# Merged feed-forward of a three-layer tower: all four relus of a batch on ScalarE instead of two on ScalarE and two on VectorE

**Trace summary.** How to read it: one execution, slowest core, us unless ns; L and a number is a source line. 1 busy time by engine, 2 the same in 40 slices (tenths; PEclk the granted TensorE clock), 3 DMA queues, 4 the chain that set the end, 5 groups by cost and what they waited for, 6 DMA issues and landing times. The chain is left out here.

```text
span 302.5 us, 6182 instructions
## 1 busy us (share of the span) xinstructions
PE 268.0 (89%) x1814; PEld 242.0 (80%) x1814; DVE 245.3 (81%) x755; ACT 150.7 (50%) x419; POOL 167.4 (55%) x240
## 2 busy tenths in 40 slices
PE   5999999969999995278899999998999899999981
PEld 4899999957787873166789998887999899888881
DVE  1898888966578686458899998887779679999995
ACT  2165455652656446367689997643001544444410
POOL 0532236022857746653655553338879577777752
PEclk9999999997999999559999999999979999999997
DMA  7993000000000000000000000000000001111111
GB/s 209 388 437 155 2 1 0 3 0 2 0 0 1 2 2 0 0 0 2 1 0 4 0 4 0 3 1 2 0 2 0 2 0 35 38 35 37 36 55 52
DMA packets 6559, 11.44 MB, mean 38 GB/s; under 512 B 504, under 2 KB 5240, under 8 KB 6144
## 3 DMA queue, kind: packets, MB, share of 16 engines
q1 hardware_dynamic: 6528, 11.06, 10.1%
HBM read 8.96 MB, written 2.10 MB: 37 GB/s over the span
## 5 line engine op out<-in xcount | busy, mean ns | idle before, releaser
L1199 POOL TENSOR_SCALAR onehot<-z_all,res 128x256 fp32r<-128x256 int32 x16 | 14.8, 926 | 33.0 <-PE bank L465 25.8
L717 PE MATMUL bank<-w2m,z_all 128*128 128x128 f32 x256 | 31.2, 275 | 0.6 <-DVE z_all L1154 0.6
L717 PEld LDWEIGHTS bank<-w2m,z_all 128*128 128x128 f32 x256 | 29.9, 192 | 0.8 <-issue 0.8
L1238 POOL TENSOR_TENSOR hid_lo<-hid_act,hid_hi 128x512 fp32r<-128x512 f32 x16 | 20.7, 1296 | 17.4 <-ACT hid_hi L772 16.8
L848 ACT ACTIVATE z_all<-bank,b1m 128x256 f32<-128x256 f32 x32 | 13.4, 470 | 31.9 <-PE bank L707 31.9
L705 PE MATMUL bank<-w_hi,x_hi 128*128 128x256 f32 x64 | 19.5, 305 | 3.8 <-POOL x_lo L1300 3.0
L1300 POOL TENSOR_TENSOR x_lo<-w1m,x_hi 128x512 fp32r<-128x512 f32 x16 | 20.9, 1307 | 0.0
L984 DVE TENSOR_SCALAR hid_hi<-bank,nbvec 128x512 fp32r<-128x512 f32 x16 | 12.0, 747 | 10.2 <-PE bank L545 9.4
L746 ACT ACTIVATE probT<-bank 128x512 f32<-128x512 f32 x16 | 9.6, 597 | 19.5 <-PE bank L483 19.5
L738 ACT ACTIVATE prob<-bank,nmax 128x256 f32<-128x256 f32 x32 | 14.8, 471 | 7.4 <-DVE nmax L908 7.3
L642 PE MATMUL bank<-gdiag,tv 128*128 128x128 f32 x128 | 17.4, 294 | 1.2 <-DVE gdiag L1103 1.2
(11 more groups left out here) (229 smaller groups left out, 954.9 us busy)
## 6 DMA issues: line engine op xcount, KB each, us to landing
tv<-in_tv_W SPq DMA_DIRECT2D x2, 2048.0 KB, 18.0
out<-prob SPq DMA_DIRECT2D x16, 128.0 KB, 1.8
z_all<-in_x SPq DMA_DIRECT2D x1, 1024.0 KB, 9.2
later_in<-in_later SPq DMA_DIRECT2D x1, 647.0 KB
z_all<-in_x SPq DMA_DIRECT2D x2, 256.0 KB, 5.6
z_all<-in_x SPq DMA_DIRECT2D x1, 512.0 KB, 7.1
res<-in_ffn SPq DMA_DIRECT2D x1, 512.0 KB, 10.1
res<-in_tables SPq DMA_DIRECT2D x1, 261.5 KB, 2.9
```

The source lines that it names most:

```text
L717: mm = pe.matmul(o_b[u][:, k * P:(k + 1) * P], hid2[:, u, f, k * P:(k + 1) * P], w2m[:, b, f, :], start=(f == 0), stop=(f == FCH - 1))
L1238: pool.tensor_tensor(hid_lo[:, f, :], hid_act[:, k, :], hid_hi[:, f, :].bitcast(F32), ALU.subtract).then_inc(lo_pool, 1)
```

**Timings so far.**

- time, median of 3 (lowest to highest): 306.18 us (306.12 to 306.27)
- the profiled execution: its time, its span: 304.25 us, 302.5 us
- busy share of the span: TensorE, VectorE, ScalarE, GpSimd: 89%, 81%, 50%, 55%
- VectorE relu, L1154, 128x256, 32 times: 13.5 us, 461 ns each
- ScalarE relu, L848, 128x256, 32 times: 13.4 us, 470 ns each
- ScalarE rounding, L841 and L842, 16 times each: 416 and 622 ns each
- 264 to 272 us: busy TensorE, VectorE, ScalarE, GpSimd: 7.40, 8.00, 3.34, 6.22 us
- granted TensorE clock from 232 to 296 us: 1.00

**Reference program.**

```python
x = layernorm(h)
W1m = W1 + einsum('be,efd->bfd', g, tv_W1)      # 16 x 512 x 128
W2m = W2 + einsum('be,edf->bdf', g, tv_W2)      # 16 x 128 x 512
hid = relu(einsum('bsd,bfd->bsf', x, W1m) + b1m[:, None, :])
out = einsum('bsf,bdf->bsd', hid, W2m) + b2m[:, None, :]
res = x + out
return h + (res - mean(res)) * rsqrt(var(res) + 1e-5) * lng + lnb
```

**Modification.** VectorE's relu stage goes, with its semaphore `relu2_dve`. ScalarE's relu stage runs over all four quarters, the first two after the first bank of the batch is done, the others after the second, and counts four on `relu2_act` for each batch. In `project_out` TensorE no longer waits for all relus of the batch ahead of the first product; it waits for each quarter ahead of the first product that reads it. The bias column is named by a plain slice, as the loops are unrolled.

```diff
             def hidden(b, u):
                 after(pe, split_ready, b + 1)
                 for f in range(FCH):
-                    after(pe, (relu2_act, relu2_dve)[f // 2], 2 * (b - 1))
+                    after(pe, relu2_act, 4 * (b - 1) - (2 if f < 2 else 0))
@@
             def project_out(b, u):
                 after(pe, res_ready, b - 1)
-                after(pe, relu2_act, 2 * (b + 1))
-                after(pe, relu2_dve, 2 * (b + 1))
                 for k in range(2):
                     for f in range(FCH):
+                        if k == 0:
+                            after(pe, relu2_act, 4 * b + f + 1)
                         mm = pe.matmul(o_b[u][:, k * P:(k + 1) * P], hid2[:, u, f, k * P:(k + 1) * P],
@@
             def relu_d(b, u):
-                for f in range(2):
-                    after(act, hid2_ready, 2 * b + 1)
-                    after(act, out_ready, b - 1)
-                    act.activation(hid2[:, u, f, :], bank[2 * u][:, f * T:(f + 1) * T], ACT.Relu,
-                                   bias=b1m[:, f, bass.ds(b, 1)]).then_inc(relu2_act, 1)
+                after(act, out_ready, b - 1)
+                for f in range(FCH):
+                    after(act, hid2_ready, 2 * b + 1 + f // 2)
+                    act.activation(hid2[:, u, f, :], bank[2 * u + f // 2][:, f % 2 * T:(f % 2 + 1) * T], ACT.Relu,
+                                   bias=b1m[:, f, b:b + 1]).then_inc(relu2_act, 1)
@@
-            def relu_d(b, u):
-                for f in range(2, 4):
-                    after(dve, hid2_ready, 2 * b + 2)
-                    after(dve, out_ready, b - 1)
-                    dve.tensor_scalar(hid2[:, u, f, :], bank[2 * u + 1][:, (f - 2) * T:(f - 1) * T],
-                                      b1m[:, f, bass.ds(b, 1)], 0.0, add, ALU.max).then_inc(relu2_dve, 1)
-
@@
-            pipeline(dve, [(relu_d, 0), (residual_d, 1), (center, 2), (stats_d, 1), (finish, 2), (aggregate_d, 1)], NB, unroll=4)
+            pipeline(dve, [(residual_d, 1), (center, 2), (stats_d, 1), (finish, 2), (aggregate_d, 1)], NB, unroll=4)
```

More of the change, by code:

```diff
@@ L315, in build @@
             sem(n) for n in ("g_pe", "gates_ready", "biases_pe", "biases_ready", "merged_pe", "merged_dve"))
-        hid2_ready, hi_ready, split_ready, relu2_act, relu2_dve, out_ready, mb_ready, hlb_ready = (
-            sem(n) for n in ("hid2_ready", "hi_ready", "split_ready", "relu2_act", "relu2_dve", "out_ready", "mb_ready",
+        hid2_ready, hi_ready, split_ready, relu2_act, out_ready, mb_ready, hlb_ready = (
+            sem(n) for n in ("hid2_ready", "hi_ready", "split_ready", "relu2_act", "out_ready", "mb_ready",
                              "hlb_ready"))
```

**After the run.** The edit saved 1.2% of the run time.

| | before | after |
|---|---|---|
| time, median | 306.15 us (4 runs, 305.43 to 306.27) | 301.7 us (4 runs, 300.99 to 302.66) |
| profiled execution: time, span | 304.25 us, 302.5 us | 300.99 us, 299.2 us |
| residual adds, first and last start | 242.8, 296.1 us | 242.7, 292.7 us |
| interval of two adds in the middle of the stage | 3.78 us | 3.46 us |
| 264 to 272 us: busy VectorE, ScalarE, GpSimd | 8.00, 3.34, 6.22 us | 7.89, 5.75, 6.90 us |

The ratio after to before is 0.9875, with a 95% interval from 0.9844 to 0.9905: the kernel is faster. How much faster depends on what is compared: the medians differ by 4.45 us, the ratio makes 3.8 us of 306.15, and the two profiled executions differ by 3.26 us.

What follows compares the result with a forecast made beforehand. VectorE was taken to bound the feed-forward stage at 3.78 us per batch, then TensorE at 3.3. The last add would come at 290.8 instead of 296.1 us; 5.0 of those 5.3 us subtracted gave 301.2 us, range 300.2 to 302.9.

Steps and rivals of the forecast that it cites:

- VectorE was bounded by 3.78 us of its own work per batch: Feed-forward stage before the change: VectorE never idles and starts a batch's residual add every 3.78 us, so it bounds the stage.
- VectorE would need about 3.0 us per batch after the change: Feed-forward stage: taking 0.84 us of relu per batch off VectorE leaves it about 3.0 us.
- TensorE, or a loop over three batches, would be the new bound at 3.3 us: Feed-forward stage: TensorE needs 3.26 us per batch unblocked; the VectorE, GpSimd and TensorE loop 3.2 to 3.3; 3.3 taken.
- a loop over three batches: Residual add to variance 3.26 us, GpSimd to TensorE's start 3.11, both TensorE stages 3.3 to 3.5: 9.6 to 9.9 us.
- the last add would come 5.3 us sooner: End of the feed-forward stage: thirteen intervals of 3.3 us and one of about 2.0 put the last add at 290.8 us.
- The 0.3 us that were taken off for imperfect overlap: Whole stage: some waits will not overlap so well, so 5.0 us is subtracted instead of 5.3.
- ScalarE has room for the relus: ScalarE idled 2.12 us before its own relus; with all four it rises to 2.7 us per batch, below the period.
- the serial chain of relu, rounding and split: Relus ahead of rounding on ScalarE chain rounding, split and next inner layer serially: interval about 3.9 us, kernel 308 us.
- the other side: The case that the change makes the kernel slower, chance 0.04; its strongest way is a serial chain, giving 308 us.

**Why the prediction came out near in time, and where its reasons failed.**

The predicted 301.2 us (range 300.2 to 302.9) lies 0.5 us from the measured 301.7, and the direction was right. The nearness is in part luck. The forecast took 5.0 us off a median of 306.18 us. In the profiled executions the kernel went from 304.25 to 300.99 us, 3.26 us less, and 5.0 us off 304.25 would have been 299.25. The medians differ by 4.45 us because the runs before (305.43 to 306.27) all lie above the profiled one, while the profiled run after is the lowest of its four. Three of the steps behind the sum failed.

**That VectorE was bounded by 3.78 us of its own work per batch: wrong.** Its work was 2.68 us. At the end of the stage, where GpSimd has no more splits to make, the unchanged kernel does the same VectorE work, two relus included, in 2.68 us from add to add. The other 1.1 us of each interval (0.48 in the second centering instruction, 0.61 in the first finish instruction) were holds: a VectorE instruction with two SBUF tensor inputs stood still while GpSimd's tensor_tensor ran, and was recorded as busy. The means of 528 and 550 ns for centering and finish, where the free length is 335, were the sign that was passed over. With those two stages reading their second tensor from PSUM, and the number of instructions unchanged, the kernel before had an interval of 3.22 us with its relus in place.

**That VectorE would need about 3.0 us per batch after the change, and have slack: wrong.** It stayed busy for 7.89 of 8 us. The relus took 0.76 us away, but VectorE then came to its finish stage while GpSimd's splits ran, and its holds grew from 1.09 to 1.44 us (0.76 + 1.36 less twice 0.34); a further tenth went by ahead of the finish stage, which started 0.51 us after the statistics (before: 0.40) and 0.09 us behind the end of the root that it needs. What is left is 1.92 us of work, and 1.92 + 1.44 + 0.1 is the interval of 3.46 us.

**That TensorE, or a loop over three batches, would be the new bound at 3.3 us: wrong.** The interval was 3.46 us. TensorE's own pace was sized well (3.26 us forecast, 3.22 us once the holds were removed), but in the changed kernel it waited 0.17 us per batch for GpSimd's split. In the loop over three batches, the piece from the residual add to the variance on GpSimd was kept at 3.26 us; it took 3.70 (266.67 to 270.37 us), as it contains the longer holds. What bounds the interval is a ring of two engines: GpSimd works 3.00 us from variance to the end of the second split, the second finish instruction is held to that end, and the aggregate behind it starts GpSimd's next round 0.47 us later. 3.00 + 0.47 is the interval. Before the change it was 3.06 + 0.73, since one more finish instruction lay behind the end of the split. **The main cause of the gain is this shorter hand-over, 0.73 to 0.47 us in each batch**, with 0.06 us that GpSimd gained on its own work: 0.32 us times the eleven intervals of the steady part is 3.5 us, and the last add came 3.4 us sooner (292.7 against 296.1). Three runs bear it out. With half of the relus moved, one of the two, the interval was the same 3.46 us, where work on VectorE as the bound would have given half of the gain, 3.62 us. The time was 302.15 us, against 304.92 of the kernel before on the same chip. With the holds removed, the kernel with two relus on VectorE and the one with all on ScalarE both ran at 3.22 us, so the change had nothing left to win.

The Trainium skill, on its page "SBUF — State Buffer", section "Who interferes with whom", says that a VectorE instruction with two SBUF inputs contends with a GpSimd instruction that reads SBUF, and that the later one blocks fully. The traces agree for the splits: both finish instructions end 0.15 us behind a GpSimd instruction, and from PSUM the same pair takes 0.59 us under a running split. They do not for the root, a 128x2 GpSimd instruction of 0.71 us that reads SBUF as well: two centering instructions that overlapped it took 0.60 us for the pair, against 0.61 with GpSimd idle (at 291.11 us).

**That the last add would come 5.3 us sooner: too much, it came 3.4 us sooner.** The forecast added thirteen intervals of 3.3 us and a last one of 2.0 us to the second add, 44.9 us. Measured were 44.6 us for the thirteen (246.15 to 290.77 us, 3.43 us each) and 1.93 for the last, 46.6 us. The mis-sized term was the interval, 3.46 instead of 3.3 us in the eleven of the steady part. The third add starts at 249.4 us in both kernels; only behind it is time won. The 0.3 us that were taken off for imperfect overlap covered a small part of that error.

**That ScalarE has room for the relus: right.** It rose from 3.34 to 5.75 busy us out of 8, and still waited 1.08 us per batch ahead of its relus, which took 1.57 us instead of the forecast 1.7. TensorE was not held up by them: with one wait for all four relus instead of one for each quarter, the stage took 49.8 us from first to last add, with the finer waits 50.0.

**That the serial chain of relu, rounding and split would lengthen the interval to 3.9 us, as the other side had it: it did not occur.** Rounding ended before GpSimd asked for it in the steady part (at 269.96 us for a split that began at 271.34); GpSimd waited for it twice at the head of the stage, 4.11 and 0.32 us against 3.38 and none before.

**What to carry to other kernels.**

An engine that is busy all the time need not be full of work. Compare the length of one instruction where its neighbour is idle with its mean where both run, and look whether its ends follow the ends of the neighbour's instructions; here 335 ns against up to 1360 in the steady part. Where two engines hold each other, as here, taking work off one of them shortened the interval only where it changed which instruction fell behind the other engine's end. Reading the second tensor of both stages from PSUM, had its data been there, would have been worth 0.56 us per batch instead of 0.32. Not tried was the order: with the aggregate ahead of the finish stage on VectorE, GpSimd's next round would not stand behind a held instruction.

**What the runs showed of the hardware.**

- GpSimd's 128x256 and 128x512 tensor_tensor held VectorE's scalar_tensor_tensor with both tensors in SBUF, but not its batch statistics (one SBUF input, 0.27 us under a running split), nor its add of PSUM and SBUF (0.42 us at 270.16 under the split that began at 270.08, in the kernel before with the PSUM operands; 0.38 to 0.43 elsewhere).
- A GpSimd tensor_tensor of two columns (the root, 0.71 us long) held nothing: of the centering pair that began at 266.98, the second instruction began while the root (267.21 to 267.92) was running, and the pair took 0.60 us, its free length. Whether it is the size or the operation (the root is a power, the splits are subtractions) that makes the difference was not tested.
- An instruction that started first was not overtaken: the centering instruction of 268.71 kept its 0.34 us when GpSimd's split began at 268.83, and that split took 0.81 us instead of 0.73. The centering instruction behind it began inside the split and was held to 0.15 us past its end.
- TensorE's granted clock was 0.50 (the 1.2 GHz level) from 220 to 225 us and 0.50 to 0.54 from 225 to 230 us in two profiled executions, those of the kernels with the PSUM operands; in those before and after the change it was 0.66 and then 1.00. In all four TensorE was recorded busy for 5.00 of 5 us from 215 to 220 us, at 0.93 to 1.00. The cause was not tested.
